# Ternary FFN weight left uncentred, squares read off a product's diagonal, and two blocks' taps moved ahead of the dt chain

## The diff under test

`w_proj_tern` gets a column of ones and goes to TensorE as it is. Its column sums are kept as `w_sum`, and `less_mean` takes mean times `w_sum` from the result. Squares on ACT, their adds on POOL and `square_sums` go; in their place TensorE multiplies `ghi` with `ghi` and `glo` side by side (`gram`), and DVE sums the diagonal with a mask of ones and twos. ACT now makes the top part, DVE the rest alone. In the mixer, `taps(3, 0)` and `taps(4, 0)` stand ahead of the dt chain, `taps(0, 1)` in their old place. In both FFNs `project` and `hidden` are interleaved anew; before the last FFN one warming run of products is left out, and `output` and `normed` stand earlier.

```diff
             def hidden(r):
                 for j in range(PAIRS):
                     gelu(r, j)
-                    if j >= 1:
-                        square(r, j - 1)
-                square(r, PAIRS - 1)
+                    top(r, j)
...
+                nc.scalar.activation(pair_view(ghi, r, j), halves(g[:, i % 3, :]), ACT.Copy, scale=g_scale).then_inc(s_ghi, 1)
...
-                dve.wait_ge(s_gelu, i + 1)
-                nc.vector.tensor_scalar(pair_view(ghi, r, j), halves(g[:, i % 3, :]), g_scale, None, ALU.mult).then_inc(s_ghi, 1)
                 dve.wait_ge(s_ghi, i + 1)
                 nc.vector.scalar_tensor_tensor(pair_view(glo, r, j), halves(g[:, i % 3, :]), g_scale, pair_view(ghi, r, j),
                                                ALU.mult, ALU.subtract).then_inc(s_glo, 1)
+            def diagonal(r):
...
+                dve.wait_ge(s_gram, r + 1)
+                for e in range(HT):
+                    nc.vector.scalar_tensor_tensor(gram_out[:, r % 2, e, :], gram(r, e), g_square, diag_sb[:, :], ALU.mult, ALU.mult,
+                                                   accum_out=g_sq[:, r % 2, e:e + 1]).then_inc(s_msq, 1)
...
+            def less_mean(r):
...
+                    nc.vector.scalar_tensor_tensor(dst[:, (r % 2) * HT + e, :], w_sum[:, :], g_mean[:, r % 2, e:e + 1], (ps_p, ps_q)[r % 2][:, e, 0:DM],
+                                                   ALU.mult, ALU.add).then_inc(s_less, 1)
...
-            for b in range(0, KG, 2):
-                nc.vector.scalar_tensor_tensor(w_center[:, b:b + 2, 0:DM], w_proj_tern[:, b:b + 2, :], float(HID),
-                                               ps_colsum.unsqueeze(1).to_broadcast([P, 2, DM]), ALU.mult, ALU.subtract).then_inc(s_center, 1)
-            hidden(0, 3)
+            nc.vector.tensor_scalar(w_sum[:, :], ps_colsum, g_scale, -1.0, ALU.mult, ALU.mult).then_inc(s_wsum, 1)
...
             taps(0, 0)
             taps(2, 0)
+            taps(3, 0)
+            taps(4, 0)
             dve.wait_ge(s_dte, 1)
...
-            taps(3, 0)
-            taps(4, 0)
+            taps(0, 1)
             dve.wait_ge(s_exps, 3)
...
-            taps(0, 1)
             taps(5, 0)
...
-                if j == PAIRS - 1 and r != 1:
-                    square_sums(r)
...
+                blocks = [(e, b, slice((r % 2) * HALF + e * P, (r % 2) * HALF + (e + 1) * P)) for e in range(HT) for b in (2 * j, 2 * j + 1)]
+                for e, b, tok in blocks:
+                    last = nc.tensor.matmul(gram(r, e), ghi[:, b, tok], g_parts[:, b, :, tok], start=(e == 0 and b == 0), stop=(b == KG - 1),
+                                            skip_group_check=True)
+                if j == PAIRS - 1:
+                    last.then_inc(s_gram, 1)
...
-            for j in range(1, PAIRS):
-                hidden(0, j)
-            hidden(1, 0)
+            hidden(0, 1)
+            hidden(0, 2)
...
-            hidden(1, 1)
             pe.wait_ge(s_consts, 4)
             project(0, 0)
+            hidden(0, 3)
...
+            project(0, 1)
+            hidden(1, 0)
+            project(0, 2)
+            hidden(1, 1)
+            project(0, 3)
             hidden(1, 2)
-            project(0, 1)
+            project(1, 0)
             hidden(1, 3)
-            project(0, 2)
-            project(0, 3)
-            project(1, 0)
             project(1, 1)
...
             turn_rows(4)
-            warm(WARM7, ps_s)
+            output(TILES - 1)
             hidden(2, 0)
             hidden(2, 1)
-            output(TILES - 1)
             hidden(2, 2)
             project(2, 0)
+            turn_rows(5)
             hidden(2, 3)
-            turn_rows(5)
             project(2, 1)
             hidden(3, 0)
             project(2, 2)
             hidden(3, 1)
+            project(2, 3)
             hidden(3, 2)
+            project(3, 0)
             hidden(3, 3)
-            project(2, 3)
-            for j in range(PAIRS):
-                project(3, j)
+            project(3, 1)
+            project(3, 2)
+            project(3, 3)
```

More of the change, by code:

```diff
@@ L76, in macaron_kernel @@
         w_fc_raw, w_proj_raw = sb("w_fc_raw", [P, KX, HID]), sb("w_proj_raw", [P, KG, DM])
-        w_fc_tern, w_proj_tern = sb("w_fc_tern", [P, KX, HID], f16), sb("w_proj_tern", [P, KG, DM], f16)
+        w_fc_tern, w_proj_tern = sb("w_fc_tern", [P, KX, HID], f16), sb("w_proj_tern", [P, KG, DM + 1], f16)
         sz = sb("sz", [P, TILES, DI])
         w_fc_sign = flat(sz)[:, 0:KX * HID // 2].bitcast(f16).rearrange("p (a b) -> p a b", a=KX)
-        w_proj_sign = flat(sz)[:, KX * HID // 2:KX * HID].bitcast(f16)
-        w_center = sb("w_center", [P, KG, DM + 1], f16)
+        w_proj_sign = flat(sz)[:, KX * HID // 2:KX * HID].bitcast(f16).rearrange("p (a b) -> p a b", a=KG)
+        w_sum = sb("w_sum", [P, DM])
         w_in_raw = sb("w_in_raw", [P, KX, INP])
@@ L101, in macaron_kernel @@
         g = sb("g", [P, 3, 2 * HALF])
-        gsq = sb("gsq", [P, 2, PAIRS, 2 * HALF])
-        ghi, glo = sb("ghi", [P, KG, LEN], f16), sb("glo", [P, KG, LEN], f16)
+        past = sb("past", [P, 3, LEN])
+        diag_sb, gram_out, g_sq = sb("diag_sb", [P, 2 * P]), sb("gram_out", [P, 2, HT, 2 * P]), sb("g_sq", [P, 2, HT])
+        g_parts = sb("g_parts", [P, KG, 2, LEN], f16)
+        ghi, glo = g_parts[:, :, 0, :], g_parts[:, :, 1, :]
         g_mean, g_msq, g_var, g_eps, g_rstd, g_out = [sb(n, [P, 2, HT]) for n in
@@ L127, in macaron_kernel @@
         y_ch = [flat(w_in_raw)[:, j * LEN:(j + 1) * LEN] for j in range(XB)]
-        fed, held, read = [gsq[:, 0, j, :] for j in range(3)]
+        fed, held, read = [past[:, j, :] for j in range(3)]
         step_decay, pick = shrink, cb[:, 0, :]
@@ L214, in conv_done, with gram, rows_bank @@
             return (TAPS - 1) * (DVE_TAPS.index((i, h)) + 1)
+        def gram(r, e):
+            bank = ps_n if r % 2 else ps_c
+            return bank[:, e * 2 * P:(e + 1) * 2 * P]
+        def rows_bank(u):
+            return ps_c if u == 2 else ps_n
         def pair_view(x, r, j):
@@ L221, in decay_of @@
             return decayT[:, at:at + HEADS]
[L223 to L233, removed]
         def since(eng, sem, value):
@@ L265, in _ @@
             nc.gpsimd.memset(ones_f16[:, :], 1.0).then_inc(s_consts, 1)
-            nc.gpsimd.memset(w_center[:, :, DM:DM + 1], 1.0).then_inc(s_consts, 1)
+            nc.gpsimd.memset(w_proj_tern[:, :, DM:DM + 1], 1.0).then_inc(s_consts, 1)
             pool.wait_ge(s_consts, 4)
@@ L372, in high @@
                 dst = xm if STAGE[u] == 1 else xhi[STAGE[u]]
-                nc.scalar.activation(dst[:, :, part], halves(ps_n[:, :]), ACT.Copy).then_inc(s_xhi, 1)
+                nc.scalar.activation(dst[:, :, part], halves(rows_bank(u)[:, :]), ACT.Copy).then_inc(s_xhi, 1)
             def gelu(r, j):
@@ L378, in gelu, with top @@
                 since(act, s_glo, i - 2)
-                since(act, s_gsq, i - 2)
                 nc.scalar.activation(g[:, i % 3, :], ps_a[i % 2][:, :], ACT.Gelu, scale=fc_scale).then_inc(s_gelu, 1)
-            def square(r, j):
+            def top(r, j):
                 i = r * PAIRS + j
                 act.wait_ge(s_gelu, i + 1)
-                since(act, s_pj, r - 1)
-                nc.scalar.activation(gsq[:, r % 2, j, :], g[:, i % 3, :], ACT.Square).then_inc(s_gsq, 1)
+                nc.scalar.activation(pair_view(ghi, r, j), halves(g[:, i % 3, :]), ACT.Copy, scale=g_scale).then_inc(s_ghi, 1)
             def hidden(r):
@@ L399, in proj_sign @@
             def proj_sign(k):
-                rows = slice(k * KG // 2 * DM, (k + 1) * KG // 2 * DM)
-                nc.scalar.activation(w_proj_sign[:, rows], flat(w_proj_raw)[:, rows], ACT.Sign).then_inc(s_sign2, 1)
+                rows = slice(k * PAIRS, (k + 1) * PAIRS)
+                nc.scalar.activation(w_proj_sign[:, rows, :], w_proj_raw[:, rows, :], ACT.Sign).then_inc(s_sign2, 1)
+            act.wait_ge(l_ident, 16)
+            nc.scalar.activation(diag_sb[:, 0:P], ident_sb[:, :], ACT.Copy).then_inc(s_mask, 1)
+            nc.scalar.activation(diag_sb[:, P:2 * P], ident_sb[:, :], ACT.Copy, scale=2.0).then_inc(s_mask, 1)
             act.wait_ge(l_fc[0], 16)
@@ L416, in _ @@
                 nc.scalar.activation(w_proj_mag[:, rows, :], w_proj_raw[:, rows, :], ACT.Abs, accum_out=proj_abs[:, k:k + 1]).then_inc(s_abs2, 1)
-            act.wait_ge(s_fcs, 6)
+            proj_sign(0)
+            act.wait_ge(s_fcs, 1)
             gelu(0, 0)
+            act.wait_ge(s_fcs, 5)
+            top(0, 0)
             high(1)
-            proj_sign(0)
+            proj_sign(1)
             gelu(0, 1)
[L422 to L427, removed]
+            top(0, 1)
+            gelu(0, 2)
+            top(0, 2)
+            gelu(0, 3)
+            top(0, 3)
             gelu(1, 0)
-            square(1, 0)
+            top(1, 0)
             gelu(1, 1)
-            square(1, 1)
+            top(1, 1)
             gelu(1, 2)
-            square(1, 2)
```

(141 more changed lines are left out.)

44 lines of the change are left out of this document (15 added, 29 removed).

## The program it belongs to

```python
def layer_norm(x):                       # EPS = 1e-06
    mean = jnp.mean(x, axis=-1, keepdims=True)
    var = jnp.var(x, axis=-1, keepdims=True)
    return (x - mean) / jnp.sqrt(var + EPS)

def ternarize_weights(w):
    gamma = jnp.mean(jnp.abs(w))
    return jnp.sign(jnp.round(w / (gamma + EPS))) * gamma

def bitlinear(x, w):                     # x_hat is layer_norm(x), clipped at its own maximum
    return jnp.einsum('bsd,od->bso', x_hat, w_hat)

def ffn(x, w_fc, w_proj):                # w_fc (1024, 256), w_proj (256, 1024)
    return bitlinear(gelu(bitlinear(x, w_fc)), w_proj)

x = u
x = x + 0.5 * ffn(layernorm(x), w_fc, w_proj)
x = x + mamba(layernorm(x))              # z, xBC, dt = split(x @ in_proj_w.T)
                                         # xBC = silu(conv4(xBC) + conv_b); dt = softplus(dt + dt_bias)
                                         # chunked scan with exp(cumsum(dt * A)); gate; RMS norm; out_proj
x = x + 0.5 * ffn(layernorm(x), w_fc, w_proj)
```

## The kernel as it stood

| | |
|---|---|
| time, median of 3 (lowest to highest) | 142.48 us (140.76 to 143.61) |
| profiled execution: its own time, span of the slowest core | 141.97 us, 140.2 us |
| spans of the eight cores, granted clock | 134.0 to 140.2 us, 0.907 to 0.957 |
| PE busy | 108.8 us (78%) |
| DVE busy | 96.3 us (69%) |
| ACT busy | 63.4 us (45%) |
| POOL busy | 37.9 us (27%) |
| chain that ended last | PE 47%, DVE 29%, DMA 8%, issue 5%, ACT 5%, POOL 2% |

### Its profile

One profiled execution on the slowest core, in us unless ns is written; L12 is line 12 of the kernel. 1 busy time (PEld: TensorE's weight loads), 2 busy tenths in 40 slices (PEclk: granted clock), 3 DMA queues, 4 the chain that ended last, 5 costly groups with the idle time before them and its releaser, 6 DMA issues.

```text
span 140.2 us, 1711 instructions; the slowest of 8 cores (134.0 to 140.2 us)
## 1 busy us (share of the span) xinstructions
PE 108.8 (78%) x558; PEld 70.7 (50%) x558; DVE 96.3 (69%) x205; ACT 63.4 (45%) x124; POOL 37.9 (27%) x53
## 2 busy tenths in 40 slices
PE   0666497369995997459999999898999895997900
PEld 0132375248994785247544424263464773776800
DVE  0402999999394662975498298968975479899740
ACT  3237689355911176705787921405034544382000
POOL 1200102530064231004103340230633023389320
PEclk9999999968999599955999999999999998699755
DMA  3989972000000000000000000000000000000022
GB/s 101 218 180 294 358 229 85 0 7 0 2 0 0 5 0 0 0 0 0 0 0 0 0 0 0 5 0 0 2 0 0 0 5 2 0 0 2 12 68 82
DMA packets 3580, 5.80 MB, mean 41 GB/s; under 512 B 1264, under 2 KB 2672, under 8 KB 3440
## 3 DMA queue, kind: packets, MB, share of 16 engines
q1 hardware_dynamic: 3280, 5.59, 13.8%
q10 hardware_dynamic: 288, 0.07, 0.2%
HBM read 5.13 MB, written 0.52 MB: 40 GB/s over the span
## 4 chain that ended last, share of the span: by engine, by line
PE 47%; DVE 29%; DMA 8%; issue 5%; ACT 5%; POOL 2%; SPq 1%; POOLq 0%; DVEq 0%; ACTq 0%
DMA x<-in_u 8%; DVE glo L632 5%; PE ps_p L991 4%; PE ps_c L1171 4%; DVE ghi L630 4%; PE ps_a L1066 3%; PE ps_p L1140 3%; PE ps_q L1147 3%; PE ps_q L1066 3%; PE ps_p L1080 3%; PE ps_a L1080 2%; PE ps_a L951 2%; DVE xn L617 2%; PE ps_a L953 2%; PE ps_q L991 2%
## 5 line engine op out<-in xcount | busy, mean ns | idle before, releaser
L951 PE MATMUL ps_a<-xhi,w_fc_tern 128*128 128x256 f16 x64 | 16.9, 300 | 4.1 <-DVE w_fc_tern L677 2.4
L281 POOL TENSOR_TENSOR gsq<-gsq 128x512 f32<-128x512 f32 x9 | 12.4, 1383 | 17.2 <-ACT gsq L386 16.9
L380 ACT ACTIVATE g<-ps_a,fc_s 128x512 f32<-128x512 f32 x16 | 11.0, 685 | 13.4 <-PE ps_a L953 11.2
L953 PE MATMUL ps_a<-xlo,w_fc_tern 128*128 128x256 f16 x64 | 16.9, 299 | 0.0
L632 DVE SCALAR_TENSOR_TENSOR glo<-g,fc_s,ghi 128x512 f16<-128x512 f32 x16 | 14.9, 930 | 0.6
L630 DVE TENSOR_SCALAR ghi<-g,fc_s 128x512 f16<-128x512 f32 x16 | 11.5, 720 | 2.5 <-ACT g L380 2.5
L601 DVE BATCH_NORM_STATS2 xstat<-x 128x6 f32<-128x256 f32 x12 | 4.5, 418 | 10.4 <-DMA x<-in_u 10.3
L991 PE MATMUL ps_p<-w_center,ghi 128*128 128x257 f16 x32 | 9.0, 310 | 3.3 <-DVE w_center L714 3.3
L951 PEld LDWEIGHTS ps_a<-xhi,w_fc_tern 128*128 128x128 f16 x64 | 7.0, 109 | 7.5 <-DVE xlo L624 4.3
L272 POOL TENSOR_TENSOR xrstd<-xvar,neg_half 128x2 f32<-128x2 f32 x6 | 4.6, 762 | 21.5 <-DVE xvar L609 21.5
L386 ACT ACTIVATE gsq<-g 128x512 f32<-128x512 f32 x16 | 9.8, 628 | 0.1
(11 more groups left out here) (172 smaller groups left out, 244.1 us busy)
## 6 DMA issues: line engine op xcount, KB each, us to landing
w_in_raw<-in_w_in SPq DMA_DIRECT2D x1, 1344.0 KB, 15.8
w_fc_raw<-in_w_fc SPq DMA_DIRECT2D x2, 512.0 KB, 6.7
w_proj_raw<-in_w_proj SPq DMA_DIRECT2D x2, 512.0 KB, 12.2
x<-in_u SPq DMA_DIRECT2D x2, 256.0 KB, 7.2
w_out_sb<-in_w_out SPq DMA_DIRECT2D x1, 512.0 KB, 6.6
out<-x SPq DMA_DIRECT2D x4, 128.0 KB, 2.7
spread_sb<-in_spread SPq DMA_DIRECT2D x1, 256.0 KB, 10.9
keep_sb<-in_chunk_keep SPq DMA_DIRECT2D x1, 128.0 KB, 11.8
```

Source lines behind the costliest of these rows:

```text
L281: nc.gpsimd.tensor_tensor(acc, acc, gsq[:, r % 2, j, :], ALU.add).then_inc(s_acc, 1)
L380: nc.scalar.activation(g[:, i % 3, :], ps_a[i % 2][:, :], ACT.Gelu, scale=fc_scale).then_inc(s_gelu, 1)
L951: nc.tensor.matmul(ps_a[i % 2][:, b * HALF:(b + 1) * HALF], w_fc_tern[:, k, cols], xhi[STAGE[u]][:, k, tok], start=(k == 0), stop=False)
L953: last = nc.tensor.matmul(ps_a[i % 2][:, b * HALF:(b + 1) * HALF], w_fc_tern[:, k, cols], xlo[STAGE[u]][:, k, tok], start=False, stop=(k = ...
```

## Measured

New time over old: 0.942, so faster.

| | before | after |
|---|---|---|
| time, median (lowest to highest) | 141.91 us (140.76 to 143.61), 4 runs | 133.70 us (132.52 to 135.37), 4 runs |
| span of the slowest core in the profile | 140.2 us | 132.2 us |
| mean granted clock, by core | 0.907 to 0.957 | 0.940 to 0.974 |

The ratio of the times is 0.942, with a 95% interval of 0.929 to 0.955: the change makes the kernel faster by 8.2 us.

The account below looks back on a forecast made before the run. The prediction saw TensorE waiting for DVE in the first FFN and mixer, and DVE nearly always busy in the last FFN. Gains of about 2.5, 3.5 and 3.5 us, together 9.5, gave 133.0 us, between 129.0 and 138.0 8 times in 10.

Parts of the forecast that it names:

- The mixer's term: Mixer: two blocks' taps fit mostly into DVE's 2.46 us wait, TensorE goes on at about 57.5 instead of 61.08; about 3.5 us.
- part of this comes back: Mixer, after TensorE's idle time: at clock 0.67 eight products took 3.78 us instead of 1.89; part of this is regained.
- DVE's remaining taps bound the gain: Mixer: the taps still left on DVE limit the gain to about 3.5 us.
- The first FFN's term: First FFN: centring, top part and 1.68 us of square sums go, 3.5 us of products come; net gain about 2.5 us.
- The last FFN's term: Last FFN: half of DVE's splitting on ACT, TensorE sets the pace, ending near 129.5 instead of 133.5; about 3.5 us.
- The contention term: First FFN: the rest alone took 0.75 us against a mean of 0.93, so without POOL's adds it should be shorter.
- The way to the other side: Both FFNs: TensorE-bound at 1.2 GHz, 64 extra products cost 13.4 us, eating all gains, about 144 us; slower: 0.03.

## Afterwards

### Why the prediction came out right in sum, and where its terms were off

The prediction said 133.0 us (129.0 to 138.0) and the time is 133.7 us. The sum was right by luck: one term that was too small and two that were too large made up for each other.

**The main cause is the move of two blocks' taps ahead of the dt chain.** In the mixer DVE now works them before it needs the exponentials of dt, and TensorE no longer waits for them. With this move alone in the kernel before, the kernel took 134.6 us at a ratio of 0.946 (0.931 to 0.961, from few runs), and the cores with a granted clock of 0.88 or more, over all runs, had a median span of 129.6 us against 137.0 before and 130.2 with the whole change. With everything but the move it was 137.6.

**The mixer's term: 3.5 us forecast, 6.0 measured.** The mechanism was right. DVE had idle time while it waited for the exponentials of dt, the taps fitted in, and TensorE's wait of about 3.6 us went. Mis-sized was what comes behind the wait, which the prediction put as "part of this comes back" and "DVE's remaining taps bound the gain", and for which its 3.5 us left nothing beside the wait. The stretch from the first dt product to the decays' transposes fell from 25.0 to 19.0 us. TensorE starts the held-back products 3.7 us earlier, and takes 7.2 us from there to the last of the transposes, not 9.6. With products on constants put into the unchanged wait, these 9.6 us became 7.9: they kept the clock at 1.00 where it had been 0.50 and 0.66. So 1.7 us are the clock; the other 0.7 are left by subtraction, and there the trace has a second, shorter wait for the next block's taps. The clock came back whole (1.00 from 60 to 70 us on core 5, where it had been 0.76), and DVE's taps set no new bound: the next stretch stayed at 6.6 us. The Trainium skill, "TensorE: Matmul & The Clock Gate", Part 1, says that an idle array is clocked at 1.2 GHz and that activity releases 2.4; by that rule, the trace agrees: 0.50 is 1.2 GHz, and in the kernel before it begins, on all eight cores, inside the wait or within 2 us of its end.

**The first FFN's term: 2.5 us forecast, 0.7 measured.** The centring did go, and with it TensorE's wait for it. But the prediction took the new products to lie "partly" in idle time; they filled it, and the stage started later. Stretches of 5 us on core 5 of the kernel before (the first number behind the length is TensorE's busy time):

```profile
15.00:20.00 5.00, 4.21 (x21) 3.38 (x22) 4.79 (x17) 4.33 (x7) 0.00 (x0) 1.00 0.90 273
20.00:25.00 5.00, 3.99 (x35) 3.10 (x33) 4.96 (x6) 4.59 (x9) 1.19 (x1) 1.00 0.18 68
25.00:30.00 5.00, 2.17 (x21) 1.72 (x19) 4.93 (x8) 2.87 (x5) 1.56 (x3) 1.00 0.01 2
```

and after:

```profile
15.00:20.00 5.00, 2.17 (x10) 1.33 (x11) 4.57 (x15) 4.47 (x7) 0.69 (x1) 1.00 0.93 320
20.00:25.00 5.00, 5.00 (x26) 3.82 (x25) 3.78 (x9) 3.63 (x6) 0.00 (x0) 1.00 0.23 82
25.00:30.00 5.00, 5.00 (x48) 4.42 (x47) 3.02 (x5) 2.32 (x4) 0.00 (x0) 1.00 0.01 3
```

TensorE is fully busy from 20 to 30 us. The 3.5 us of new products (32 at 0.11 us) stand where 3.8 us of idle time were (5 - 3.99 and 5 - 2.17). But from 15 to 20 us it is busy 2.17 us where it had been 4.21. Part of that is an earlier piece on DVE that the prediction overlooked: the norm of the second half's input, `normed(1)`, now stands behind three more parts of the ternary weight, and TensorE waits 1.11 us for it (it turned the second half's rows at 19.69 us on this core, at 17.45 before). What this costs was not measured by itself. Nor do the new products account for all that is missing: with three quarters of them left out in both FFNs, 2.6 us of work in this one, the time from the first gelu to the first dt product fell by 1.0 us alone (24.1 against 25.1). The rest stays open.

**The last FFN's term: 3.5 us forecast, 0.6 to 0.7 measured for scan end and FFN together.** The FFN itself came out near the forecast: from the last gate to the last mean 24.9 us against 28.1, so 3.2. Part of this is not the rewrite's, as the same stretch took 27.2 us with the taps alone moved. TensorE set the pace as forecast, a pair of blocks every 2.2 us; with three quarters of the new products left out this stretch took 21.9. The step that failed is one the prediction didn't have: `normed(4)`, the norm of the last FFN's first half, now stands ahead of the scan's last block in DVE's list, and its input comes from POOL, which gives it only after the norm factor of an earlier block. DVE waits 2.70 us, and TensorE behind it idles 2.77 us and is granted 0.66 of its clock from 102 to 107 us (core 5). The scan stretch grew from 27.7 to 30.2 us. With `normed(4)` put back behind the last gate it was 27.7 again, and the cores with a granted clock of 0.88 or more took 126.3 us against 130.2. So this one line cost 3.9 us, more than the 3.3 us that the FFN rewrite brings without it (126.3 against the 129.6 of the taps alone).

**The contention term was right, as far as it was tested.** The prediction expected the rests to get shorter without POOL's adds. They fell from a mean of 930 ns to 749. In the kernel before, a rest that ran beside POOL's adds took 1.63 us (at 25.40 us on core 5), one a little later without them 0.75. The Trainium skill, "Trainium Architecture — The Big Picture", section "What this means for kernel authors", says that DVE and GpSimd share a port of SBUF under an exclusive lock; the trace agrees as to the slowing and doesn't show the lock itself. No run took the adds away alone, so the reason for the shorter rests is read from these rows; what they brought in time was not measured.

**The way to the other side did not come.** The prediction feared that TensorE, as the limit of both FFNs, would be granted 1.2 GHz for long. It did set the pace of the last FFN and was busy without a break from 20 to 30 us in the first, but the mean granted clock rose (0.940 to 0.974, from 0.907 to 0.957). Gone on all eight cores is the time at 0.50 behind the mixer's wait, and on the six that had it the one in the last FFN; a new one came behind the wait for `normed(4)`, on six cores. The 144 us given for this way do not follow from its 13.4 us either: 3.5 to 7.0 of these are in the 133.0 us already, so that they would make 139.4 to 142.9 us.

### What to carry to other kernels

Look for the place where an engine's in-order list holds ready work behind a wait, and move the ready work in front: here some 3 us of taps moved into idle time were worth 7 us, as the engine behind them waited too and its clock fell. The same test applies to each line that is moved forward: ask when its input comes, not when its turn comes; one norm moved ahead of its input took back 3.9 us. And before work is shifted to an engine to relieve another, count its idle time in that stage: 3.5 us of new products filled 3.8 us of idle time, and of the 2.5 us hoped for 0.7 came.

### What the runs showed of the hardware

- Around a wait of TensorE of some 3.6 us its granted clock was 0.50 in the 4 us in which the wait ended and 0.66 in the next 4 (core 5). Fourteen products of 512 columns on constants in the same gap kept it at 1.00 and made the kernel 3.1 us faster on the median core with a granted clock of 0.88 or more, though they compute nothing.
- The same output product of eight f32 matmuls took 3.28 us behind 2.77 us of idle time, and 1.99 us where TensorE had hardly waited.
- An accumulating DVE operation of 128 x 256 takes 0.48 us and a separate read of the accumulator of 0.08 us; the diagonals of a half's two token blocks together took 0.90 us, less than the 1.23 us of twelve f32 products with one column that they replace.
